# One-core RWKV layer with a routed expert layer: new order on all engines, a table of PSUM banks, a token-major channel mix, and no products on GpSimd

## The diff under test

Each PSUM product takes its bank from a table and is told which release frees it; the programs of all engines are put in a new order. The channel mix makes its gate and its product token-major, with the tokens as the stationary operand, so nothing is turned back; sigmoids there and for `r` become `0.5 * (tanh(x/2) + 1)`. The squares are all on ScalarE. GpSimd keeps the small powers and the indirect DMAs; its differences and weight remainders go to VectorE, and the last gate is one Silu on ScalarE. The rank of a token comes from two matmuls that accumulate in one bank. The rings of expert weights have 5 places instead of 3. Some of the warm-up products on TensorE go.

```diff
-    SLOT_BANK = (6, 5, 6)
-    OUT_BANK = (7, 2, 7)
-    RING = 3
+    RING = 5
...
+        k_bank = banks("4261")
...
+        hidden_bank = banks("71342571320673250674561056724536")
...
+        ffn_out_bank = banks("4767")
...
-            def less_before(b, ready, mixed_last, done):
...
-                nc.gpsimd.tensor_tensor(diff[:, b % 2, :], hT[:, q, here], hT[:, q, before],
-                                        ALU.subtract).then_inc(done, 1)
...
-            def gate_times(b):
-                pool.wait_ge(s["gate_sigmoid"], b + 1)
-                nc.gpsimd.tensor_tensor(gate[:, tls(b), :], gate[:, tls(b), :], moe[:, tls(b), :],
-                                        ALU.mult).then_inc(s["gate_ready"], 1)
...
+            scatter(15)
             x2_root(0)
             x2_root(1)
-            h3_diff(0)
-            h3_diff(1)
             x2_root(2)
-            h3_diff(2)
+            gather(0)
+            gather(1)
+            gather(2)
             x2_root(3)
...
+            gather(3)
...
+                nc.tensor.matmul(rank_bank[:, 0:E * TILES], tri_less[:], onehot[:, :, :].rearrange("p e t -> p (e t)"),
+                                 start=True, stop=False)
+                pe.wait_ge(s["ones_ready"], 1)
+                pe.wait_ge(s["run_ready"], 1)
+                nc.tensor.matmul(rank_bank[:, 0:E * TILES], ones[:], run[:, :, :].rearrange("p e t -> p (e t)"),
+                                 start=False, stop=True).then_inc(s["counts_done"], 1)
...
+                    last = nc.tensor.matmul(ffn_gate_bank[b][:, t * P:(t + 1) * P], mixed[:, b % 2, 1, t * P:(t + 1) * P],
+                                            weight("ffn_wr"), start=True, stop=True)
...
-            def ffn_turn(b):
...
+            def ffn_out(b, c, *free):
+
+                if free:
+                    pe.wait_ge(*free)
+                pe.wait_ge(s["ffn_square_ready"], b * HC + c + 1)
+                for t in range(CHUNK):
+                    last = nc.tensor.matmul(ffn_out_bank[b][:, t * P:(t + 1) * P], hid[:, b % 2, c, t * P:(t + 1) * P],
+                                            weight("ffn_wv", c), start=(c == 0 and t == 0),
+                                            stop=(c == HC - 1 and t == CHUNK - 1))
...
+                nc.scalar.activation(gate[:, tls(b), :], moe[:, tls(b), :], ACT.Silu).then_inc(s["gate_ready"], 1)
...
+                nc.vector.tensor_tensor(diff[:, b % 2, :], hT[:, q, here], hT[:, q, before], ALU.subtract).then_inc(done, 1)
...
+            def weight_b(name, low, high, split_a, split_b):
+                dve.wait_ge(split_a, 1)
+                nc.vector.tensor_tensor(low[:, :], wts[:, wcol[name][0]:wcol[name][1]], high[:, :].bitcast(F32),
+                                        ALU.subtract).then_inc(split_b, 1)
...
-            def ffn_square(b, c):
...
-                nc.vector.tensor_tensor(hid[:, b % 2, c, :], hid[:, b % 2, c, :], hid[:, b % 2, c, :],
-                                        ALU.mult).then_inc(s["ffn_hidden_ready"], 1)
...
+                nc.vector.scalar_tensor_tensor(out=gated[:, b % 2, :, :], in0=rf_tanh[:, b % 2, :, :], scalar=1.0,
+                                               in1=ffn_out_bank[b][:, :].rearrange("p (t d) -> p t d", d=D), op0=ALU.add,
+                                               op1=ALU.mult).then_inc(s["ffn_gated"], 1)
...
+            def last_gated(i):
+                dve.wait_ge(s["ffn_out_done"], BLOCKS)
+                dve.wait_ge(s["last_factor"], 1)
...
+            wk_low()
             h_offset(2)
-            att_mix(0)
-            att_mix(1)
+            shift_diff(0)
             h_offset(3)
+            ow1_low()
+            mix_r(0)
+            mix_v(0)
+            mix_k(0)
             route_choose()
+            shift_diff(1)
+            shift_diff(2)
+            mix_v(1)
+            mix_r(1)
+            route_slots()
...
```

More of the change, by code:

```diff
@@ L211, in tls, with banks @@
             return slice(b * CHUNK, (b + 1) * CHUNK)
+        def banks(digits):
+            return [bank[int(n)] for n in digits]
+        turn_xn_bank = banks("1457")
+        turn_h_bank = banks("0017")
+        k_bank = banks("4261")
+        v_bank = banks("0274")
+        r_bank = banks("6047")
+        over_hidden_bank = banks("3651350365074260")
+        over_out_bank = banks("2374")
+        over_turn_bank = banks("1536")
+        turn_slots_bank = banks("250")
+        hidden_bank = banks("71342571320673250674561056724536")
+        y_bank = banks("65402114")
+        y_turn_bank = banks("41243053")
+        att_bank = banks("1135")
+        turn_h3_bank = banks("7726")
+        ffn_hidden_bank = banks("6126102510435104")
+        ffn_gate_bank = banks("0732")
+        ffn_out_bank = banks("4767")
+        logits_bank, rank_bank = banks("23")
         block = ctx.enter_context(nc.Block())
@@ L239, in _ @@
                 load_w2(e)
[L240 to L263, removed]
+            load_slots()
+            load_w1(0 + RING)
+            load_w2(0 + RING)
+            load_w1(1 + RING)
+            load_w2(1 + RING)
+            store_rows(0)
+            load_w1(2 + RING)
+            store_rows(1)
+            load_w2(2 + RING)
+            store_rows(2)
+            store_rows(3)
+            store_rows(4)
+            store_rows(5)
+            store_rows(6)
+            store_rows(7)
+            store_block(0)
+            store_block(1)
+            store_block(2)
+            store_last(0)
+            store_last(1)
             sp.wait_ge(s["out_stored"], 16 * (BLOCKS + 1))
@@ L363, in _ @@
             input_roots(2)
-            shift_diff(0)
+            h_root(2)
             input_roots(3)
-            h_root(2)
             h_root(3)
[L368 to L374, removed]
+            scatter(0)
+            scatter(1)
+            scatter(2)
+            scatter(3)
+            scatter(4)
+            scatter(5)
+            scatter(6)
@@ L375, in _ @@
+            scatter(7)
+            scatter(8)
+            scatter(9)
+            scatter(10)
+            scatter(11)
+            scatter(12)
+            scatter(13)
+            scatter(14)
+            scatter(15)
             x2_root(0)
             x2_root(1)
-            h3_diff(0)
-            h3_diff(1)
             x2_root(2)
-            h3_diff(2)
+            gather(0)
+            gather(1)
+            gather(2)
             x2_root(3)
-            for t in range(3):
-                gather(t)
@@ L384, in _ @@
[L384 to L391, removed]
+            gather(3)
+            gather(4)
+            gather(5)
+            gather(6)
+            gather(7)
+            gather(8)
+            gather(9)
+            gather(10)
+            gather(11)
+            gather(12)
+            gather(13)
@@ L394, in _, with turn_xn @@
+            gather(14)
+            gather(15)
         @block.tensor
         def _(pe):
-            def turn_xn(b):
+            def turn_xn(b, *free):
                 if b == 0:
                     pe.wait_ge(s["ident_ready"], 1)
-                if b >= 2:
-                    pe.wait_ge(s["xnT_ready"], b - 1)
+                if free:
+                    pe.wait_ge(*free)
                 pe.wait_ge(s["xn_ready"], CHUNK * (b + 1))
                 for t in range(CHUNK):
-                    last = nc.tensor.transpose(bank[b % 2][:, t * P:(t + 1) * P], xn[:, b * CHUNK + t, :], ident[:])
+                    last = nc.tensor.transpose(turn_xn_bank[b][:, t * P:(t + 1) * P], xn[:, b * CHUNK + t, :], ident[:])
@@ L414, in turn_h @@
                 last.then_inc(s["h_turned"], 1)
[L416 to L421, removed]
-                    pe.wait_ge(s["early_weights_loaded"], 16)
-                pe.wait_ge(ready, b + 1)
-                if b:
-                    pe.wait_ge(used, b)
-                nc.tensor.matmul(bank[3 + n][:, :], weight(name), mixed[:, b % 2, n, :], start=True,
-                                 stop=True).then_inc(done, 1)
@@ L429, in route_logits, with project, project_k @@
-            def route_logits(b):
+            def project(name, mixed_n, ready, done, out, b, *free):
+                pe.wait_ge(s["early_weights_loaded"], 16)
+                if free:
+                    pe.wait_ge(*free)
+                pe.wait_ge(ready, b + 1)
+                nc.tensor.matmul(out[:, :], weight(name), mixed[:, b % 2, mixed_n, :], start=True, stop=True).then_inc(done, 1)
+            def project_k(b, *free):
+                project("wk", 0, s["mixed_k"], s["k_done"], k_bank[b], b, *free)
@@ L435, in route_logits, with count_tokens @@
                 for t in range(b * CHUNK, (b + 1) * CHUNK):
-                    last = nc.tensor.matmul(bank[7][:, 0:E * TILES].rearrange("p (e t) -> p e t", e=E)[:, :, t],
+                    last = nc.tensor.matmul(logits_bank[:, 0:E * TILES].rearrange("p (e t) -> p e t", e=E)[:, :, t],
```

(256 more changed lines are left out.)

961 lines of the change are left out of this document (508 added, 453 removed).

## The computation

```python
def _L0_attn_ref(x, ...):                      # x is the normalised input
    h = layer_norm(x, ln_att_g, ln_att_b); sx = time_shift(h)
    k = (h * att_mix_k + sx * (1.0 - att_mix_k)) @ att_wk      # v likewise
    r = jax.nn.sigmoid((h * att_mix_r + sx * (1.0 - att_mix_r)) @ att_wr)
    x = x + r * wkv(att_time_decay, att_time_first, k, v) @ att_wo
    h = layer_norm(x, ln_ffn_g, ln_ffn_b); sx = time_shift(h)
    kf = jnp.square(jax.nn.relu((h * ffn_mix_k + sx * (1.0 - ffn_mix_k)) @ ffn_wk))
    rf = jax.nn.sigmoid((h * ffn_mix_r + sx * (1.0 - ffn_mix_r)) @ ffn_wr)
    return x + rf * (kf @ ffn_wv)

def _L0_ffn_ref(input, ...):
    eid = jnp.argmax(probs, axis=-1)
    rank = (jnp.cumsum(onehot, axis=0)[jnp.arange(N), eid] - 1.0).astype(jnp.int32)
    valid = rank < C; pos = jnp.where(valid, rank, 0)
    buf = jnp.zeros((E, C, Dq), xf.dtype).at[eid, pos].add(xf * vmask)
    h = jax.nn.relu(jnp.einsum('ecd,edh->ech', buf, w1) + b1[:, None, :])
    y = jnp.einsum('ech,ehd->ecd', h, w2) + b2[:, None, :]
    yov = jax.nn.relu(xf @ ow1 + ob1) @ ow2 + ob2
    return y[eid, pos] * vmask + yov * (1.0 - vmask)

s = _L0_attn_ref(xn, ...); g = _silu(_L0_ffn_ref(xn, ...))
return x + s * g
```

## The kernel as it stood

| | before |
|---|---|
| time, median of 3 runs | 141.57 us (140.86 to 142.45) |
| the profiled execution: time, span | 141.55 us, 139.5 us |
| mean granted TensorE clock | 0.936 of full speed |
| TensorE busy | 116.0 us (83% of the span), 536 matmuls |
| VectorE busy | 113.1 us (81%) |
| ScalarE busy | 92.2 us (66%) |
| GpSimd busy | 70.3 us (50%) |
| TensorE's longest wait for the slots from DRAM | 4.3 us, until 58.2 us |
| expert rows: last copy, store, first and last gather in the chain of waits | 100.12 us, 100.50 us, 102.2 us, until 127.23 us |

### Profiler output for the unedited kernel

How to read it: one execution, slowest core, us unless ns; L and a number is a source line. 1 busy time by engine, 2 the same in 40 slices (tenths; PEclk the granted TensorE clock), 3 DMA queues, 4 the chain that set the end, 5 groups by cost and what they waited for, 6 DMA issues and landing times. The chain is left out here.

```text
span 139.5 us, 1931 instructions
## 1 busy us (share of the span) xinstructions
PE 116.0 (83%) x536; PEld 81.8 (59%) x536; DVE 113.1 (81%) x248; ACT 92.2 (66%) x181; POOL 70.3 (50%) x75
## 2 busy tenths in 40 slices
PE   5959994999999994399999673999999999999030
PEld 5947843445486542374998563898866664477010
DVE  1899999999629999965699999899987951971993
ACT  3578939877999895087968675298799593363000
POOL 5699930267878881012040340043638887889500
PEclk9999999999999999658999999599999999999855
DMA  3899910001100001500216543200002111030042
GB/s 101 255 288 360 322 27 0 0 19 38 55 32 21 13 17 33 157 0 0 74 59 217 151 148 129 75 24 26 24 24 61 34 31 32 6 94 8 0 150 75
DMA packets 15097, 11.08 MB, mean 79 GB/s; under 512 B 1292, under 2 KB 13606, under 8 KB 14960
## 3 DMA queue, kind: packets, MB, share of 16 engines
q1 hardware_dynamic: 14064, 9.67, 22.5%
q0 software_dynamic: 1024, 1.30, 3.5%
HBM read 8.36 MB, written 3.41 MB: 84 GB/s over the span
## 5 line engine op out<-in xcount | busy, mean ns | idle before, releaser
L329 POOL DMA_INDIRECT slot_rows<-xn,slot x16 | 19.2, 1202 | 6.6 <-issue 4.6
L315 POOL TENSOR_TENSOR diff<-hT 128x512 f32<-128x512 f32 x8 | 9.6, 1204 | 23.6 <-ACT hT L891 16.1
L294 POOL TENSOR_TENSOR rstd<-var_eps,minus_half 128x4 f32<-128x4 f32 x12 | 14.1, 1198 | 14.0 <-DVE var_eps L1248 11.7
L350 POOL DMA_INDIRECT moe<-y_rows,slot x16 | 17.5, 1096 | 6.1 <-issue 4.3
L1093 DVE SCALAR_TENSOR_TENSOR mixed<-diff,par,hT 128x512 f32<-128x512 f32 x20 | 17.1, 911 | 0.0
L484 PE MATMUL bank<-hid,wts 128*128 128x512 f32 x32 | 15.4, 626 | 0.0
L451 PE MATMUL bank<-act_a,w_a 128*128 128x512 f32 x28 | 14.7, 525 | 0.0
L515 PE MATMUL bank<-xnT,w_sb 128*128 128x160 f32 x64 | 12.1, 317 | 0.0
L867 ACT ACTIVATE e_hid<-bank,par 128x160 f32<-128x160 f32 x32 | 11.0, 395 | 1.4 <-PE bank L524 0.9
L426 PE MATMUL bank<-mixed,wts 128*128 128x512 f32 x24 | 11.3, 599 | 0.0
L453 PE MATMUL bank<-act_a,w_b 128*128 128x512 f32 x28 | 11.1, 396 | 0.0
(11 more groups left out here) (136 smaller groups left out, 273.5 us busy)
## 6 DMA issues: line engine op xcount, KB each, us to landing
w_sb<-w_dram SPq DMA_DIRECT2D x16, 256.0 KB, 3.1
wts<-weights_dram SPq DMA_DIRECT2D x1, 1152.0 KB, 8.1
x_sb<-x_dram SPq DMA_DIRECT2D x3, 256.0 KB, 3.7
out_dram<-x_sb SPq DMA_DIRECT2D x3, 256.0 KB, 2.3
slot_rows<-zeros SPq DMA_DIRECT2D x1, 640.0 KB, 9.5
mixed<-slot_rows SPq DMA_DIRECT2D x1, 640.0 KB, 4.2
y_rows<-y_sb SPq DMA_DIRECT2D x8, 80.0 KB, 1.7
x_sb<-x_dram SPq DMA_DIRECT2D x2, 128.0 KB, 2.3
```

The lines of the kernel that those rows point to most:

```text
L294: nc.gpsimd.tensor_tensor(rstd[:, n, tls(b)], var_eps[:, n, tls(b)], minus_half[:, :], ALU.pow).then_inc(done, 1)
L329: nc.gpsimd.indirect_dma_start(slot_rows, bass.IndirectOffsetOnAxis(ap=slot[:, t:t + 1], axis=0), xn[:, t, :], None, bounds_check=SLOTS - ...
L350: nc.gpsimd.indirect_dma_start(moe[:, t, :], None, y_rows, bass.IndirectOffsetOnAxis(ap=slot[:, t:t + 1], axis=0), bounds_check=SLOTS - 1, ...
```

## Measured

Change in run time: -11.8%.

| | before | after |
|---|---|---|
| time, median | 141.22 us | 124.72 us |
| ratio to before | | 0.882 (95% interval 0.878 to 0.886) |
| profiled execution: time, span | 141.55 us, 139.5 us | 123.86 us, 122.1 us |
| mean granted TensorE clock | 0.936 | 0.986 |
| TensorE, VectorE busy | 116.0, 113.1 us | 110.1, 101.9 us |

The change made the kernel 11.8% faster. The forecast was 128 us, within 121 to 137. Now and then an execution is over 1.5% longer than the fastest of the same kernel: the ratios leave such executions out, the medians contain them.

What follows compares the result with a forecast made beforehand. A chain sets the end: last expert's rows, sixteen GpSimd gathers, gate and finishing. Experts ending near 94 us, gathers 20.8, store 1.8 and about 9 give 126 us of span; with 2 us beyond the span, 128 us, range 121 to 137.

Steps and rivals of the forecast that it cites:

- main term: Expert stage: load after the wait for slots comes some 6 us forward, so experts end near 94 instead of 100.5 us.
- some 9 us end the kernel: After gathers and their store: a gate, VectorE's last steps and the final store, together about 9 us.
- slots 6 us earlier: TensorE's wait for slots, 50 to 60 us: scatters without differences between them and earlier indices bring load some 6 us forward.
- The gathers: 20.8 us forecast: GpSimd's queue after the experts: a gather starts about every 1.3 us, so sixteen are 20.8 us.
- about 4 us less for this queue: GpSimd's gathers: without GpSimd's products they need about 4 us less.
- the strongest way to a slower kernel: Stricter fixed orders, block 3's last root behind three gathers: one late release holds every queue, 146 us; slower 0.05.
- the way over the gathers and the way over TensorE end together: After the experts: gathers, store and finishing give 126 us of span; the channel mix on TensorE gives the same.
- the forecast said about 30: Channel mix on TensorE takes about 30 us after the experts.
- VectorE: 6 to 8 us less forecast: VectorE's busy time: moved squares, differences and remainders come out even; fewer collisions and mixes at 911 ns save 6 to 8 us.
- TensorE: 3 us less forecast: TensorE drops the turns of the channel mix, about 3 us.
- The clock: Between 50 and 60 us TensorE idles 4.3 us at a clock of 0.83, waiting for the slots.

## Looking back

### Why the prediction was right

**The time and its main term.** The forecast was 128 us; 124.72 were measured. Its sum said: the slots land 6 us sooner, so the last expert's rows go out at 94 instead of 100.5 us; the sixteen gathers and their store take 22.6 us from there, and some 9 us end the kernel. The direction and the size came out, the main term did not, and that the time came so near is in part luck. The slots landed 1.5 us later. The expert stage, which the sum left as long as it was, became 13.3 us shorter (42.3 to 29.0 us), so that the rows went out at 88.7 us, 5.3 before the forecast. From there to the last gather it took 25.0 us, 2.4 more than in the sum, which hid a part of that.

The main cause of the gain is the new order on all engines together with its bank table. With the two other parts alone (GpSimd's products on VectorE, the channel mix token-major) and everything else in the old order, the kernel took 136.87 us; with everything it takes 124.72. Some 12 of the 16.5 us thus belong to the new order, its banks and the small parts that came with them (all squares on ScalarE, the sigmoids by tanh, the last gate as one Silu, the rank products, deeper rings, fewer warm-up products), which were not separated. Of these 12, about half come without the banks: in the new order with the expert stage in the old banks the ratio was 0.927, against 0.968 for the parts and 0.882 for the whole. This half is a remainder and not a run of its own, so the small parts are in it. Two of them can hardly have shortened the expert stage, where most of the gain lies: before the change VectorE's first square began at 101.6 us, after that stage had ended at 100.5, and TensorE's list of waits had none for expert weights, which deeper rings would remove. The others were not excluded. The banks give the other half, but only in the new order: free banks in the old one gave 0.999 (0.995 to 1.002). In the old order TensorE idled 4.3 us for the slots and 4.3 us for VectorE's rows, and free banks left both waits as they were. In the new order these waits are 0.7 and 0.2 us, and with the new order in the old banks TensorE waits for neither, so it is not the bank table that removes them; there the banks become the next wait (the expert stage took 35.7 instead of 29.0 us). The shares hold for parts added in this sequence: GpSimd's products are worth 3.4 us where the order is old, and their differences and remainders 5.5 us where it is new.

**How the order does it.** When the slots land, less work is left. TensorE's busy time up to then is 48.7 us before (22.74 and 25.95 in the first two stretches) and 54.4 after, VectorE's 49.6 and 51.6. Of TensorE's total, 67.3 us remained before and 55.7 after; of VectorE's, 63.5 and 50.3. The stretch that was a wait for the slots now holds shared products that used to stand behind the slots in TensorE's queue. From the landing to the end the span fell by 18.9 us, 81.3 to 62.4: 11.6 is TensorE's shorter remaining work, 7.3 its smaller idle time. Of the 11.6, 5.7 us were moved ahead of the landing; the other 5.9 are TensorE's smaller busy time as a whole (below).

**The step that failed: slots 6 us earlier.** The forecast wanted the slot table sooner, from scatters without differences between them and earlier slot indices. The indices came 0.6 us earlier (27.4 against 28.0 us), but the sixteen scatters took longer, 1308 ns each instead of 1202, and the slots landed at 59.7 us against 58.2. The groups before and after:

```profile
L329 POOL DMA_INDIRECT slot_rows<-xn,slot x16 | 19.2, 1202 | 6.6 <-issue 4.6
L349 POOL DMA_INDIRECT slot_rows<-xn,slot x16 | 20.9, 1308 | 19.4 <-DVE slot L1241 14.9
```

No difference had stood between the scatters before either; they were all ahead of them. The expert stage got shorter without its input coming sooner, which the forecast had not seen.

**The gathers: 20.8 us forecast, 22.5 measured**, from the start of the first at 91.18 us to the end of the last at 113.70. The forecast counted 1.3 us from start to start; the mean gather before, 1.10 us, with the 0.30 us between two makes 1.40, or some 22 us for sixteen. It also wanted about 4 us less for this queue without GpSimd's products; with these products moved alone the stretch of the gathers fell by 1.8 us (26.7 to 24.9). The queue lost a difference and a gate product, as said, but the root of the last block (one of the small powers, 1.17 us) now stands among the gathers. From GpSimd's timeline after the change:

```profile
94.17 1.00 POOL L359 DMA_INDIRECT moe<-y_rows,slot  x1 [0.30 <-issue]
95.19 1.17 POOL L332 TENSOR_TENSOR rstd<-var_eps,minus_half 128x4 f32<-128x4 f32 x1
96.55 1.08 POOL L359 DMA_INDIRECT moe<-y_rows,slot  x1 [0.19 <-issue]
```

From gather to gather these are 2.38 us, where 1.31 is the rule: the root costs the queue 1.07 us. Four gathers of 1.08 to 1.37 us instead of 1.00 are another 0.9 us. The root's delay was named as the strongest way to a slower kernel; it cost little, since VectorE waited 1.4 us for it and had other blocks to finish.

**The end.** From the last gather to the end 8.4 us are left of 12.3. Before, VectorE waited 3.6 us for the first of GpSimd's last three gate products, and its own product with that gate took 2.88 us beside the other two:

```profile
127.26 3.71 POOL L356 TENSOR_TENSOR kT<-kT,moe 128x512 f32<-128x512 f32 x3
128.64 2.88 DVE L1339 TENSOR_TENSOR xn<-xn,kT 128x512 f32<-128x512 f32 x1 [3.58 <-POOL kT L356]
```

With GpSimd's products moved alone, in the old order, this end took 10.9 us. After the whole change the way over the gathers and the way over TensorE end together, as forecast: the last product of the channel mix is done at 118.18 us, and VectorE's last sum that hangs on the gathers alone at 118.23. TensorE needed 29.5 us from the last expert's rows to there (88.7 to 118.2); the forecast said about 30.

**VectorE: 6 to 8 us less forecast, 11.2 measured** (113.1 to 101.9). The eight squares that left and the ten products that came balance: 6.8 us against 5.4 and 1.4. Most of the rest is found in operations that kept their work, 7.3 of the 11.2 us: the mixes 3.0 (911 to 743 ns each), the remainders of the channel mix's keys 1.4, the product with the gate 2.1 (up to 2.88 us beside a gate product of GpSimd, 0.69 after), one scan of the recurrence 0.8. They are collisions with GpSimd and no effect of the order: with GpSimd's products moved alone, in the old order, a mix took 748 ns, such a remainder 687 and the product with the gate 692. The Trainium skill, page "SBUF — State Buffer", section "Who interferes with whom", says that a VectorE operation with two SBUF inputs contends with a GpSimd operation that reads SBUF, and that the port pair they share is an exclusive lock. The trace fits that: a remainder took 2.07 us where it met a GpSimd difference of 1.06 us, and 0.68 alone, so it lost 1.39 us, more than the whole difference. VectorE's part of it started at 106.33 us, GpSimd's at 106.78, so these records don't show who must come first to win. With the differences and remainders put back on GpSimd in the new order the kernel took 129.85 us: VectorE had 6.8 us less to do and was busy 2.2 us longer, and with the differences in GpSimd's queue the slots came 1.9 us later. In the old order taking GpSimd's products away gave only 3.4 us (137.35), and there the waits for the slots and for rows remained.

**TensorE: 3 us less forecast, 5.9 measured** (116.0 to 110.1). The turns of the channel mix that went had taken 1.9 and 1.4 us, as forecast. Of the rest, most is in products that are the same in both kernels: the experts' 128 products of 160 columns took 22.6 us before and 20.7 after, the ten turns of slots 2.5 and 1.4, while the granted clock of the expert stage rose from 0.90 to 1.00.

**The clock** was counted on only in passing. With TensorE's three waits filled by products of zeros in the old order, the granted clock of the stretch after the slots rose from 0.78 to 1.00 and the kernel took 138.69 us, 1.7% less. The clock followed the idle time and accounts, taken alone, for about a seventh of the gain.

What stays open: the new order was not run with GpSimd's products and with the old banks at once, and neither the orders of the single engines nor the small parts named above were told apart.

### What to carry to other kernels

Before working on a resource that looks scarce (banks, a queue, the clock), look at what the waiting engine really waits for: here free banks in the old order were worth nothing, and six microseconds once the order had removed the waits ahead of them. When a long transfer cuts a program in two, compare how much work each engine has left when it lands; independent work that stands behind it in an in-order queue is idle time ahead of it. And a product on a side engine costs more than its own duration: by its place in that engine's queue, ahead of transfers that others wait for, and by the operations of the busy engine that it holds up meanwhile.

### What the runs showed of the hardware

- GpSimd's indirect DMAs were longer where VectorE was busier. The sixteen scatters took 1202 ns each where VectorE was busy 20.0 of 24.2 us, and 1308 ns where it was busy 25.5 of 25.8 us, with single ones up to 2.01 us. The gathers after the change, beside a VectorE busy 13.5 of 22.5 us, took 1055 ns. That VectorE's operations hold them, and which, was not isolated.
- Products of zeros in a wait of TensorE kept its clock: 1.00 instead of 0.78 in the 12 us after the wait for the slots, for 16 products that nobody reads.
- The channel mix's last product cost TensorE little more token-major than channel-major: its 128 matmul instructions of 128 columns took 15.8 us busy in the kernel after, where the channel-major ones took 10.8 us (512 columns) and 3.6 us (256 columns), 14.4 in all, and needed 3.3 us of turns besides.
